# Head quads, gates and latents of a second attention layer, a split down projection, and new orders of work

### What is the reference?

```python
x = _layernorm(x + _L0_attn_ref(x, ...))   # stage a: 16 heads of 64, window 64
x = _layernorm(x + _L0_ffn_ref(x, ...))    # stage b: sqrt((x cos)^2 + (x sin)^2)
x = _layernorm(x + _L1_attn_ref(x, ...))   # stage c, below
x = _layernorm(x + _L1_ffn_ref(x, ...))    # stage d, below

# stage c: 16 heads of 16, window 64; 8 latent heads of 16, and 64 latents to a sequence
local = _local_window_attn(Q, K, V)
lsc = jnp.einsum('bhsd,bhnd->bhsn', GQ, GK) / np.sqrt(LAT_HD)
lmask = jnp.arange(N_LATENTS)[None, :] <= (jnp.arange(Sx) // chunk)[:, None]
lp = jax.nn.softmax(jnp.where(lmask, lsc, -jnp.inf), axis=-1)
rem = (lp @ GV).reshape(Bx, Sx, LATENT_DIM) @ r_out_w
gl = jax.nn.sigmoid(jnp.einsum('bhsd,hd->bhs', Q, gate_local_w))[..., None]
gr = jax.nn.sigmoid(jnp.einsum('bhsd,hd->bhs', Q, gate_remote_w))[..., None]
out = (gl * local + gr * rem) @ w_out

# stage d: 256 -> 704 -> 256, operands quantised in blocks of 16
h = jax.nn.silu(fp4_linear(x, w_gate)) * fp4_linear(x, w_up)
return fp4_linear(h, w_down)
```

### What was edited?

1. The first weights come in pieces half as large (10 instead of 7), the second group of `x` is loaded after all of them, 17 instead of 30 filler matmuls stand around the first transposes, and the first group's fill of each weight does all its high products before it waits for the low parts.
2. Stage c: a step is 128 tokens and four heads (instead of 64 tokens and two times four heads). The gates are found with tokens as rows, 16 columns to a matmul instead of 256. The local gate is multiplied into the reciprocal of the sums; the remote part is kept by token and added through a transpose that opens the accumulation of the mixed values. The first group of each sequence has 32 latents instead of 64.
3. Stage d: the down projection is three fp32r products of high and low parts; VectorE computes the low part of `hT`.
4. New orders for every engine in stages a, c and d.

```diff
-                  for i, first, last in ((0, 0, 1), (0, 1, 2), (0, 2, 4), (1, 0, 2), (1, 2, 4), (2, 0, 2), (2, 2, 4))]
+                  for i, first, last in ((0, 0, 1), (0, 1, 2), (0, 2, 3), (0, 3, 4), (1, 0, 1), (1, 1, 2), (1, 2, 3), (1, 3, 4), (2, 0, 2), (2, 2, 4))]
...
-                    if i == 3:
+                    if i == O_PARTS - 1:
                         load_x(1)
...
-                            keep_busy(nc, spare, ident, 16)
+                            keep_busy(nc, spare, ident, 9)
...
-                            keep_busy(nc, spare, ident, 14)
+                            keep_busy(nc, spare, ident, 8)
...
+def split_product_by_part(nc, out, terms, moving_low, stationary_low):
+    for n, ((lh, _), (rh, _)) in enumerate(terms):
+        nc.tensor.matmul(out, lh, rh, start=n == 0, stop=False)
+    moving_low()
+    for (lh, _), (_, rl) in terms:
+        nc.tensor.matmul(out, lh, rl, start=False, stop=False)
+    stationary_low()
+    for n, ((_, ll), (rh, _)) in enumerate(terms):
+        ins = nc.tensor.matmul(out, ll, rh, start=False, stop=n == len(terms) - 1)
+    return ins
...
                     if kind == "g":
-                        for c in range(DC):
-                            last = nc.tensor.matmul(b[:, c * GT:(c + 1) * GT], gates[:, n, c].rearrange("p h d -> p (h d)"),
-                                                    QT[:, c, :], start=True, stop=True)
+                        by_gate = b[:, 0:2 * TILES * DC * CH].rearrange("p (i a h) -> p i a h", i=2, h=CH)
+                        for t in range(TILES):
+                            for c in range(DC):
+                                last = nc.tensor.matmul(by_gate[:, :, t * DC + c, :], QT[:, c, t * P:(t + 1) * P],
+                                                        gates[:, c], start=True, stop=True)
...
+                def gate_inverse(at, j):
+                    t, c = divmod(j, DC)
+                    v = inv[:, j].rearrange("p k u -> p (k u)")
+                    dve.wait_ge(reciprocal, at.after(4, j + 1))
+                    dve.wait_ge(gate_out, at.after(1, 1))
+                    nc.vector.scalar_tensor_tensor(v, TG[at.g][:, 0, t, c, :], 1.0, v, ALU.add, ALU.mult).then_inc(inverted, 1)
...
-                def gate_local(at, t):
-                    nc.vector.scalar_tensor_tensor(gated[0][:], TG[at.g][0][:, :, t * P:(t + 1) * P], 1.0, mixed_tile(at.n, t),
-                                                   ALU.add, ALU.mult).then_inc(lgated, 1)
-                def gated_sum(at, t):
-                    nc.vector.tensor_tensor(gated[1][:], gated[0][:], R2[at.g][:, :, t * P:(t + 1) * P], ALU.add).then_inc(summed, 1)
...
                 def mix_values(at, j):
+                    t, c = divmod(j, DC)
                     if j == 0:
                         pe.wait_ge(v_out, at.after(1, 1))
+                        pe.wait_ge(r2_out, at.after(1, 1))
...
+                    out = mixed_tile(at.n, t)[:, c, :]
+                    nc.tensor.matmul(out, R2[at.g][:, t, c * P:(c + 1) * P], ident[:], start=True, stop=False, is_transpose=True)
...
+        def reached(at):
+            return (at.g + 1) * GL
...
+                def down_chunks(at, chunks, lows):
+                    high, low = hT[at.b]
+                    for c in chunks:
+                        nc.tensor.matmul(outB[:, 0:D], high[:, c, :], W2[0][:, c, :], start=(c == 0), stop=False)
+                    for c in chunks:
+                        nc.tensor.matmul(outB[:, 0:D], high[:, c, :], W2[1][:, c, :], start=False, stop=False)
+                    pe.wait_ge(hl_out, lows)
+                    for c in chunks:
+                        ins = nc.tensor.matmul(outB[:, 0:D], low[:, c, :], W2[0][:, c, :], start=False, stop=(c == FC - 1))
+                    return ins
                 def down(at):
-                    for c in range(FC):
-                        ins = nc.tensor.matmul(outB[:, 0:D], hT[at.b][:, c, :], W2[:, c, :], start=(c == 0), stop=(c == FC - 1))
+                    down_chunks(at, range(FC), at.after(1, 1)).then_inc(multiplied, 1)
...
+                def h_low(at):
+                    high, low = [part[:].rearrange("p (b c) t -> p b (c t)", b=2) for part in hT[at.b]]
+                    dve.wait_ge(hT_out, at.after(1, 1))
+                    nc.vector.scalar_tensor_tensor(low, hB[:, :, 0:FP // 2], -1.0, high.bitcast(FP32), ALU.mult, ALU.subtract).then_inc(hl_out, 1)
```

More of the change, by code:

```diff
@@ new lines, in _ @@
+                ffn.rounds(dve, 1, 0)
+                inverse(At(2), 0, 0)
+                ffn.scales(dve, 2)
+                attention_low(At(1), 2, 0)
+                attention_low(At(1), 2, 1)
+                lowest(At(2), 1, 1)
+                inverse(At(2), 0, 1)
+                maximum(At(2), 2, 0)
+                inverse(At(2), 1, 0)
+                lowest(At(2), 2, 0)
+                ffn.rounds(dve, 1, 1)
+                maximum(At(2), 2, 1)
+                attention_low(At(1), 3, 0)
@@ new lines, in _ @@
+                normalise(At(0), 1)
+                fill(At(3), "k", 0)
+                lowest(At(2), 2, 1)
+                ffn.rounds(dve, 1, 2)
+                fill(At(3), "k", 1)
+                inverse(At(2), 1, 1)
+                ffn.rounds(dve, 1, 3)
+                fill(At(3), "k", 2)
+                attention_low(At(1), 3, 1)
+                maximum(At(2), 3, 0)
+                maximum(At(2), 3, 1)
+                fill(At(3), "k", 3)
+                lowest(At(2), 3, 0)
+                inverse(At(2), 2, 0)
@@ new lines, in _ @@
+                statistics(At(1), 0)
+                residual(At(1), 1)
+                attention_low(At(2), 0, 0)
+                lowest(At(2), 3, 1)
+                attention_low(At(2), 0, 1)
+                maximum(At(3), 0, 0)
+                inverse(At(2), 2, 1)
+                normalise(At(1), 0)
+                lowest(At(3), 0, 0)
+                inverse(At(2), 3, 0)
+                attention_low(At(2), 1, 0)
+                fill(At(3), "v", 0)
+                ffn.rounds(dve, 2, 0)
@@ L962, in fill, with x_low, w_low_half @@
                         if first:
-                            keep_busy(nc, spare, ident, 14)
+                            keep_busy(nc, spare, ident, 8)
+                        return
+                    if first and i == 1:
+                        pe.wait_ge(xh_done, 1)
+                        pe.wait_ge(w_high, pieces_used(kind, n))
+                        def x_low():
+                            pe.wait_ge(xl_done, 1)
+                        def w_low_half():
+                            pe.wait_ge(w_low, pieces_used(kind, n))
+                        for h in range(2):
+                            f = (2 * n + h) * P
+                            last = split_product_by_part(nc, b[:, h * GT:(h + 1) * GT],
+                                                         [([w[:, c, f:f + P] for w in Wq[0]], [v[:, c, :] for v in xT])
+                                                          for c in range(DC)], x_low, w_low_half)
+                        last.then_inc(q_proj, 1)
                         return
@@ L1074, in _ @@
                 fill(At(1), "q", 1)
+                scores(At(0), 2)
+                turn(At(0), 0, 1)
                 fill(At(1), "q", 2)
-                scores(At(0), 2)
                 fill(At(1), "q", 3)
                 fill(At(1), "k", 0)
+                scores(At(0), 3)
+                mix(At(0), 0, 0)
+                mix(At(0), 0, 1)
+                turn(At(0), 1, 0)
                 fill(At(1), "k", 1)
-                turn(At(0), 0, 1)
-                mix(At(0), 0, 0)
-                turn(At(0), 1, 0)
@@ L1083, in _ @@
-                scores(At(0), 3)
+                turn(At(0), 1, 1)
                 fill(At(1), "k", 2)
-                mix(At(0), 0, 1)
-                turn(At(0), 1, 1)
                 fill(At(1), "k", 3)
+                fill(At(1), "v", 0)
+                fill(At(1), "v", 1)
+                scores(At(1), 0)
                 mix(At(0), 1, 0)
                 mix(At(0), 1, 1)
-                scores(At(1), 0)
                 turn(At(0), 2, 0)
+                fill(At(1), "v", 2)
                 turn(At(0), 2, 1)
+                fill(At(1), "v", 3)
@@ L1105, in _ @@
-                mix(At(0), 3, 1)
-                fill(At(1), "v", 3)
-                scores(At(1), 2)
-                turn(At(1), 0, 1)
-                fill(At(2), "x", 0)
-                project(At(0), 3, 0)
-                project(At(0), 3, 1)
+                turn(At(0), 3, 1)
                 fill(At(2), "q", 0)
                 fill(At(2), "q", 1)
+                mix(At(0), 3, 0)
+                mix(At(0), 3, 1)
+                scores(At(1), 2)
+                turn(At(1), 0, 0)
+                turn(At(1), 0, 1)
@@ L1123, in _ @@
                 fill(At(2), "k", 3)
-                turn(At(1), 1, 1)
+                mix(At(1), 0, 1)
                 mix(At(1), 1, 0)
```

(184 more changed lines are left out.)

1405 lines of the change are left out of this document (649 added, 756 removed).

### Where does the old version spend its time?

How to read it: one execution, slowest core, us unless ns; L and a number is a source line. 1 busy time by engine, 2 the same in 40 slices (tenths; PEclk the granted TensorE clock), 3 DMA queues, 4 the chain that set the end, 5 groups by cost and what they waited for, 6 DMA issues and landing times. The chain is left out here.

```text
span 358.8 us, 10207 instructions; the slowest of 8 cores (357.2 to 358.8 us)
## 1 busy us (share of the span) xinstructions
PE 336.1 (94%) x3928; PEld 291.2 (81%) x3928; DVE 298.2 (83%) x683; ACT 250.2 (70%) x794; POOL 184.0 (51%) x230
## 2 busy tenths in 40 slices
PE   7899999999999999998999899999998789999994
PEld 5888997898889988887877667878885679999873
DVE  1489889898887899576699879889899989979974
ACT  3627865697583888883699998888889954344433
POOL 5003236162504574862645755859788834456624
PEclk9999999999999999999999999999999999999999
DMA  7974162300050343000011020020020000000012
GB/s 148 319 235 100 24 163 83 90 2 3 0 119 3 67 113 87 4 0 4 2 39 23 0 47 5 2 58 5 3 47 2 3 2 1 2 0 0 2 44 75
DMA packets 12624, 17.23 MB, mean 48 GB/s; under 512 B 1568, under 2 KB 9760, under 8 KB 12192
## 3 DMA queue, kind: packets, MB, share of 16 engines
q1 hardware_dynamic: 12576, 16.59, 18.1%
HBM read 10.03 MB, written 1.05 MB: 31 GB/s over the span
## 5 line engine op out<-in xcount | busy, mean ns | idle before, releaser
L385 POOL TENSOR_TENSOR a_probs<-a_probs,a_inv 128x512 f32<-128x512 f32 x32 | 35.2, 1102 | 78.6 <-DVE a_inv L667 78.5
L455 ACT ACTIVATE a_probs<-a_scores,a_negmax 128x128 f32<-128x128 f32 x128 | 49.7, 393 | 11.6 <-DVE a_negmax L663 11.5
L1830 ACT ACTIVATE c_probs<-c_scores,c_negmax 128x128 f32<-128x128 f32 x128 | 49.7, 394 | 1.7 <-DVE c_negmax L2027 1.7
L1705 POOL TENSOR_TENSOR c_probs<-c_probs,c_inv 128x512 f32<-128x512 f32 x32 | 34.1, 1076 | 16.9 <-DVE c_inv L2031 16.9
L198 DVE TENSOR_TENSOR a_scores<-a_score,masks 128x512 f32<-128x512 f32 x32 | 21.7, 682 | 5.2 <-PE a_score L994 4.3
L1830 ACT ACTIVATION_READ_ACCUMULATOR c_probs<-c_scores,c_negmax 128x1 f32 x128 | 24.6, 192 | 0.0
L455 ACT ACTIVATION_READ_ACCUMULATOR a_probs<-a_scores,a_negmax 128x1 f32 x128 | 24.4, 191 | 0.0
L198 DVE TENSOR_TENSOR c_scores<-c_score,masks 128x512 f32<-128x512 f32 x32 | 21.5, 679 | 2.9 <-PE c_score L2525 2.4
L663 DVE TENSOR_REDUCE a_negmax<-a_scores 128x4 f32<-128x512 f32 x32 | 21.5, 678 | 0.4
L2027 DVE TENSOR_REDUCE c_negmax<-c_scores 128x4 f32<-128x512 f32 x32 | 21.5, 678 | 0.3
L481 ACT COPY a_probsT<-a_trans 128x512 f32<-128x512 f32 x32 | 18.0, 583 | 4.5 <-PE a_trans L1005 4.5
(11 more groups left out here) (316 smaller groups left out, 1213.0 us busy)
## 6 DMA issues: line engine op xcount, KB each, us to landing
a_v_shifted<-a_v SPq DMA_DIRECT2D x6, 512.0 KB, 4.7
a_staged<-L_attn_w_qkv SPq DMA_DIRECT2D x5, 512.0 KB, 12.1
c_v_shifted<-c_v SPq DMA_DIRECT2D x12, 128.0 KB, 2.3
x<-L_attn_x SPq DMA_DIRECT2D x4, 256.0 KB, 10.1
a_staged_o<-L_attn_w_out SPq DMA_DIRECT2D x2, 512.0 KB, 13.1
out<-x SPq DMA_DIRECT2D x8, 128.0 KB, 1.7
d_rows<-L_ffn_w_down SPq DMA_DIRECT2D x1, 704.0 KB, 9.5
d_rows<-L_ffn_w_gate SPq DMA_DIRECT2D x1, 640.0 KB, 4.5
```

The source lines that it names most:

```text
L385: nc.gpsimd.tensor_tensor(e[:], e[:], inv[:, j % 2, k, :].unsqueeze(2).to_broadcast([P, QUAD, 2 * W]), ALU.mult).then_inc(normed, 1)
L455: last = nc.scalar.activation(E[j % 2][k][:, u, :], Sm[k][:, u, :], ACT.Exp, bias=negmax[:, k, u:u + 1], accum_out=sums[:, j % 2, k, u:u + 1])
L1705: nc.gpsimd.tensor_tensor(e[:], e[:], inv[:, j, k, :].unsqueeze(2).to_broadcast([P, QUAD, 2 * W]), ALU.mult).then_inc(normed, 1)
L1830: last = nc.scalar.activation(E[j][k][:, u, :], Sm[k][:, u, :], ACT.Exp, bias=negmax[:, k, u:u + 1], accum_out=sums[:, j, k, u:u + 1])
```

### What were the times without the change?

| | |
|---|---|
| median of 3 executions | 360.67 us (360.43 to 360.88) |
| span of the profiled execution, slowest core | 358.8 us (cores 357.2 to 358.8) |
| granted TensorE clock, mean of a core | 0.996 to 1.000 |
| PE busy | 336.1 us, 94% of the span |
| DVE busy | 298.2 us, 83% |
| ACT busy | 250.2 us, 70% |
| POOL busy | 184.0 us, 51% |

### What did the forecast say?

TensorE, busy 94% of the span, was taken to bound the kernel, with VectorE close behind. Stage d 1, stage c 5 and start 2 us off 360.7 gave 352.7 us; predicted 352.5 us, range 346 to 359 us.

### What happened to the run time?

The kernel now needs 5.2% less time.

| | before | after |
|---|---|---|
| median | 360.55 us (359.52 to 360.88) | 342.18 us |
| span of the profiled execution, slowest core | 358.8 us | 340.2 us |
| span of core 2, granted clock 1.000 in both | 358.8 us | 336.3 us |
| PE busy, slowest core | 336.1 us | 323.4 us |
| DVE busy, slowest core | 298.2 us | 294.6 us |

The ratio is 0.9483, 95% interval 0.9461 to 0.9505: 18.4 us less. Some executions, of either kernel, have the cores of a die at a lower granted clock and take some 5% longer (one of the four after, at 361.36 us); they are outside the ratio, and where a chip gave hardly any others, cores at full clock are compared one by one.

A forecast was written before the change was run, and what follows sets the result against it.

The forecast's parts named there:

- the new orders can move it by several us either way: Whole kernel: the new engine orders had no term in the sum, only an uncertainty of several us either way.
- I count 5 us of it, as waits between engines remain: Stage c: TensorE 6.5 us less, VectorE some 9 us net less; 5 us counted as gained.
- TensorE's own term: Stage c: narrow gates, half the latents and the remote part's transposes leave 6.5 us less on TensorE.
- The gates: Stage c: gates cost 8.4 us; with 16 columns weight loads set the pace, and 5 us go.
- Half the latents: Stage c: half the latents in two of four groups take away some 4 us of scores, transposes and products.
- The 16 transposes of the remote part: Stage c: the remote part comes back as 16 transposes, costing TensorE 2.3 us.
- VectorE was to lose 9 us: Stage c: two passes of 128x256 per tile and a quarter of latent work leave VectorE, some 9 us net.
- I count 1 us gained here: Stage d: TensorE saves 5 us, but low parts add 8 us to an already full VectorE; 1 us gained.
- The forecast of 5 us for them: Stage d: 18 fp32r products take 2.1 us against 2.75 us, 0.6 us less, over eight tiles 5 us.
- Start: 2 us: Start, DMA saturated from 10 to 20 us: smaller pieces and later second group of x bring real work 2 us earlier.
- The way to the other side: Stages d and c: VectorE's 8 us on the end's path, first mixes waiting for remote part; 363 us; slower had 0.09.

### Why was the prediction wrong?

The prediction was 352.5 us (346 to 359) and the kernel took 342.2 us, 18.4 us less than the 360.6 us of before. The direction was right; the size was less than half of what came.

**The main cause of the measured outcome: new operations and new orders gain together, with the largest part in the second attention layer (stage c).** On a core at full clock in both kernels, that stage went from 125.6 to 114.9 us, 10.7 of 22.5 us. Neither half does it alone, as far as it was tried. With the old orders and all new operations stage c took 136.1 us, 10.5 us more than before; some new steps had to be placed in those orders for that run, and better places were not sought. With the two VectorE gate passes taken out of the kernel before, its orders untouched, stage c took 125.6 us against 125.5: nothing for some 6.7 us of VectorE work. Two passes of the same size put into the changed kernel made it 6.4 us longer (121.4 us, for 9.0 us on VectorE), and the full number of latents 4.5 us longer (119.5 us). TensorE stood idle 11.45 us in stage c before and 6.19 us after. What the new orders are worth in stage c with the old operations was not measured, and stays open.

**The new orders were counted as zero.** This is the step that failed most: "the new orders can move it by several us either way". The first attention layer (stage a) shows them best, for it has the same 1835 matmuls before and after: 149.4 us became 145.5, and with the old orders put back it took 149.6 us, of which about 1.8 us were a lower granted clock from 16 to 28 us; so at least 2.3 of the 3.9 us are the orders. A page showing TensorE busy in nearly all of that stage (149.17 of 149.42 us) hid all of it, because the ends of matmuls are modelled: a transpose counts as 280 ns long while the next instruction starts 109 ns after it (the median), so a longer distance between two starts still counts as busy. Start-to-start distances (each counted up to 0.3 us, core 2) show it: 128 transposes of stage a took 14.8 us before and 13.1 after, its products with the values 18.4 and 17.5 us, its fp32r fills 70.9 and 69.5 us; together some 4 us. With the old orders put back the transposes took 14.8 us and the products with the values 18.4 us again, so this part is the orders'. The transpose itself got no cheaper (its median distance stayed at 109 ns); what stands behind a group of them changed. An fp32r product, which starts some 30 ns after the last transpose, follows 25 times instead of 11, and scores or products with the values, some 200 ns after it, 2 times instead of 9. The short distance comes back in the longer one of that first product (200 ns instead of 117), so only the other kind of joint costs time, some 90 ns each, and the split between the groups is rough. What is left is not told apart from the earlier weights.

**Stage c: "I count 5 us of it, as waits between engines remain".** The waits did not eat the gain; they shrank, from 11.45 to 6.19 us, which is as much again as what TensorE's busy time lost. TensorE's own term, 6.5 us forecast, looks nearly right beside the 5.4 us by which its busy time fell, but that is luck. Its three parts were each off. The gates were to give 5 us and gave 4.3 by busy time (8.4 to 4.1), 2.8 by starts. Half the latents were to give 4 us, and with the full number put back TensorE's busy time rose by only 2.0. The 16 transposes of the remote part were to cost 2.3 us and cost 4.5, or 3.6 by starts. That is 1.8 us or less, and with all new operations in the old orders TensorE's busy time in the stage was indeed only 1.5 us below that of before (112.6 against 114.15 us); the other 3.9 us of the fall came with the new orders. VectorE was to lose 9 us in the stage and lost 5.5 (110.35 to 104.88 us), the new gating of the reciprocals taking some of it back. The mechanism missed is that relief of VectorE becomes time only with orders made for it, as the two gate passes show, and that the orders take waits of TensorE away.

**The down projection at the end (stage d): "I count 1 us gained here", since VectorE would take over.** The stage gave 5.3 us. VectorE's low parts cost 0.94 us each, as forecast (1.0), but they lay beside TensorE's work and not before it. With fp32 put back and the low parts gone, the stage took 65.9 us against 62.7: TensorE bounds it, and the fp32r products are worth 3.2 us. The forecast of 5 us for them was too large, since it took the length of 2.75 us, which has a modelled end, for an fp32 projection; the next instruction starts 2.59 us after it (309.55 to 312.14). Measured by starts it is 2.59 against 2.21 us, 0.38 us a tile and 3.0 us for eight. The other 2.1 us came with the new orders.

**Start: 2 us.** It gave 2.6 us on core 2, at full clock in both kernels (first product with K's weights at 13.20 instead of 15.82 us), but 1.6 us as the mean of the eight cores (15.5 to 13.9 us), and nothing on core 0, the slowest after (15.1 before, 15.8 after), where TensorE stood for a weight piece and then lost clock. Right in kind, and no gain on the core that sets the time. The smaller pieces and the later second group of `x` were not tested apart.

**The way to the other side** had VectorE's 8 us on the end's path and the first mix of each group waiting for the remote part, with 363 us. Neither happened in the new orders. The first did happen with the old orders kept: there TensorE stood 22.9 us for the low parts of hT, and the kernel took 406.75 us. The low parts' places in that order were chosen for the run.

**Not forecast at all:** cores that lose clock, which took back part of the gain (last section).

### What carries over to other kernels?

Where several engines are over 85% busy (here 91, 88 and 86% of stage c) and every engine's order is fixed by hand, price a change of operations and a change of orders as one thing: VectorE work taken out gained nothing in the old orders (125.6 against 125.5 us), and all the new operations in the old orders made the kernel 45 us slower, 30 of them in stage d, where new steps had been given places in the old order that may not be the best. Take the cost of an instruction from its start to the next one's start, not from its length, and do not read a full busy bar of TensorE as "no slack": 3.9 us were hidden under 99.8%. When work added to either of two engines lengthens a stage by most of its size (5.6 us for 6.9, 6.4 us for 9.0), work on either one counts in that order; the run that added to both (4.5 us for 2.0 on TensorE and 2.5 on VectorE, with some on the other two engines) fits a stage that goes through them in turn, but does not prove it.

### What did the runs show of the hardware?

The changed kernel lets TensorE's clock fall for some microseconds on some cores, which the kernel before did not do at these places (its granted clock is 1.00 on all cores up to 30 us and from 180 to 210 us). It is not free of such falls elsewhere: in seven more executions the mean clock of its cores was 0.988 to 1.000. On core 0 of the changed kernel TensorE stood 2.19 us for the low part of the second weight piece; its products then started every 0.21 us instead of 0.12, from 10.04 us until 13.2 us. Timeline and window of core 0:

```profile
10.04 0.55 PE L53 MATMUL a_fill<-a_xT_h,a_wq_h 128*128 128x256 f32 x1 [2.19 <-DVE a_wq_l L709]
10.40 0.41 PE L54 MATMUL a_fill<-a_xT_l,a_wq_h 128*128 128x256 f32 x1
10.61 0.41 PE L55 MATMUL a_fill<-a_xT_h,a_wq_l 128*128 128x256 f32 x1
```

```profile
10.00:13.30 3.30, 3.25 (x15) 3.29 (x16) 1.39 (x2) 1.94 (x4) 0.00 (x0) 0.51 1.02 311
```

The granted clock of that window is 0.51, the lower of the two levels (1.2 GHz), and 1.00 in the next. Core 2 stood only 0.38 us at the same place and kept its clock. A second such stretch follows at 193.15 us, after core 0 had stood 1.91 us for `c_latent_v`. Core 2 stood 1.89 us there (at 190.54 us) and kept its clock, so the length of the last wait does not decide alone. The Trainium skill, "TensorE: Matmul & The Clock Gate", section "What's actually happening", says that the clock follows how busy TensorE has been; both falls agree with that in kind. What it costs can be read over the cores: five of the eight had a clock of 0.83 from 190 to 200 us and ended at 338.0 to 340.2 us, the three others had 1.00 there and ended at 336.3 to 337.0. Core 0 alone had both falls and was the slowest.
